# Rotary and distance attention on Trainium2: four score banks instead of three, scores two ahead, one A.V bank in the rotary core

## The diff under test

In the rotary core the score banks become 0, 1, 2 and 5 instead of 0, 1 and 2; bank 5 was the second A.V bank, so A.V keeps bank 4 alone. Scores are issued two units ahead instead of four (`ahead`), and A.V follows one step earlier (`lag` 0 instead of 1). In the distance core bank 5 joins the score banks too; there it was and is also the bank of the projection, which runs after the last unit. The relative attention keeps its three banks.

```diff
--- before.py
+++ after.py
@@ -1776,9 +1776,9 @@
             extra=lambda n, q: self.causal[:, (TB - 1 - q) * P:S],
             factor=lambda n: 1.0,
             v=lambda n, k: self.v[:, k, n * 64:n * 64 + 64], rows=rows, share=1,
-            banks=(0, 1, 2), turns=(3, 6), av=(4, 5), acts=lambda q, lane: lane == 1, lag=1,
-
-            weights=[self.wo[:, j, :] for j in range(self.PAIRS)], bias=None, ot=self.q, project=7, ahead=4, behind=1, late=5)
+            banks=(0, 1, 2, 5), turns=(3, 6), av=(4,), acts=lambda q, lane: lane == 1, lag=0,
+
+            weights=[self.wo[:, j, :] for j in range(self.PAIRS)], bias=None, ot=self.q, project=7, ahead=2, behind=1, late=5)
 
     def sync(self, eng):
         m, s = self.m, self.s
@@ -1890,7 +1890,7 @@
             extra=lambda n, q: self.const[:, n:n + 1].to_broadcast([P, S]),
             factor=lambda n: self.scale[:, n:n + 1],
             v=lambda n, k: values[:, k, n, :], rows=lambda n: slice(n // 4 * 32, n // 4 * 32 + 32), share=4,
-            banks=(0, 1, 2), turns=(3, 6, 7), av=(4,), acts=lambda q, lane: lane % 2 == 1, lag=0,
+            banks=(0, 1, 2, 5), turns=(3, 6, 7), av=(4,), acts=lambda q, lane: lane % 2 == 1, lag=0,
             weights=[m.mat("po")], bias="l3_bo", ot=ot, project=5, ahead=2, behind=1, late=3,
             sums=m.gates[3][:, 0:OWN * H], busy=0)
```

## The computation

```python
def _L1_attn_ref(x, wq, bq, wk, bk, wv, bv, wo, bo):      # "rotary": DK = DV = 64, causal
    q, k = _rope(q, k)
    scores = jnp.einsum('bhqd,bhkd->bhqk', q, k)
    scores = jnp.where(causal[None, None], -jnp.inf, scores)
    attn = jax.nn.softmax(scores / math.sqrt(DK), axis=-1)
    out = jnp.einsum('bhqk,bhkd->bhqd', attn, v)
    return out @ wo.T + bo

def _L3_attn_ref(x, W_qkv, b_qkv, W_proj, b_proj):        # "distance": head width 8, not causal
    qk = jnp.einsum('bhnd,bhmd->bhnm', q, k)
    sim = -ALPHA * (q_row_2[:, :, None, None] - 2.0 * qk + k_col_2[:, :, None, None]) / denom[:, :, None, None]
    attn = jax.nn.softmax(sim, axis=-1)
    weighted = jnp.einsum('bhnm,bhmd->bhnd', attn, v)
    return weighted @ W_proj + b_proj

x = x + 0.5 * _L0_ffn_ref(...); x = x + _L0_attn_ref(...); x = x + 0.5 * _L0_ffn_ref(...)
x = x + 0.5 * _L1_ffn_ref(...); x = x + _L1_attn_ref(...); x = x + 0.5 * _L1_ffn_ref(...)
x = x + 0.5 * _L2_ffn_ref(...); x = x + _L2_attn_ref(...); x = x + 0.5 * _L2_ffn_ref(...)
x = x + 0.5 * _L3_ffn_ref(...); x = x + _L3_attn_ref(...); x = x + 0.5 * _L3_ffn_ref(...)
```

## The kernel as it stood

| | |
|---|---|
| time, median | 984.91 us |
| profiled execution: its time, its span | 984.28 us, 982.4 us (slowest of 8 cores, 959.5 to 982.4) |
| busy over the span | TensorE 85%, VectorE 57%, ScalarE 44%, GpSimd 27% |
| TensorE in 352 to 438 us (rotary core) | 84.14 of 86.00 us busy, granted clock 0.94 |
| TensorE in 891 to 938 us (distance core) | 40.44 of 47.00 us busy, granted clock 0.84 |

### Profiler output for the unedited kernel

One profiled execution on the slowest core, in us unless ns is written; L12 is line 12 of the kernel. 1 busy time (PEld: TensorE's weight loads), 2 busy tenths in 40 slices (PEclk: granted clock), 3 DMA queues, 4 the chain that ended last, 5 costly groups with the idle time before them and its releaser, 6 DMA issues. The chain is left out here.

```text
span 982.4 us, 13711 instructions; the slowest of 8 cores (959.5 to 982.4 us)
## 1 busy us (share of the span) xinstructions
PE 831.2 (85%) x4549; PEld 585.1 (60%) x4549; DVE 557.9 (57%) x1407; ACT 430.3 (44%) x974; POOL 262.7 (27%) x305
## 2 busy tenths in 40 slices
PE   4867676785998999996998999879799988988968
PEld 2324444564784355565886675468667747844658
DVE  4454545553535755554446686564568857745754
ACT  2454445532760044454656662310276603225842
POOL 1011111201323533343326971031296400000000
PEclk9555666787899879997899999869689999975999
DMA  8398898704103200004105120100332011100001
GB/s 258 124 276 264 232 228 230 189 1 131 45 1 107 97 1 1 1 1 132 44 1 168 48 66 1 38 1 1 75 103 81 25 56 45 46 3 1 1 24 33
DMA packets 57254, 78.17 MB, mean 80 GB/s; under 512 B 5585, under 2 KB 41441, under 8 KB 56930
## 3 DMA queue, kind: packets, MB, share of 16 engines
q1 hardware_dynamic: 57186, 77.31, 27.2%
HBM read 57.25 MB, written 20.05 MB: 79 GB/s over the span
## 5 line engine op out<-in xcount | busy, mean ns | idle before, releaser
L75 PE MATMUL bank<-parts 128*128 128x512 f32 (+1 forms) x346 | 144.0, 416 | 25.6 <-ACT arena L599 9.5
L1286 PE MATMUL bank<-mats,arena 128*128 128x128 f32 x544 | 102.0, 332 | 42.9 <-ACT arena L1298 34.5
L79 PE MATMUL bank<-parts 128*128 128x512 f32 (+1 forms) x346 | 135.6, 392 | 0.0
L76 PE MATMUL bank<-parts 128*128 128x512 f32 (+1 forms) x346 | 135.6, 392 | 0.0
L1254 ACT ACTIVATE arena<-arena,small 128x512 f32<-128x512 f32 (+3 forms) x160 | 103.8, 650 | 67.2 <-DVE small L1241 67.0
L1286 PEld LDWEIGHTS bank<-mats,arena 128*128 128x128 f32 x544 | 72.2, 167 | 85.6 <-ACT arena L1298 49.0
L75 PEld LDWEIGHTS bank<-parts 128*128 128x128 f32 x346 | 68.1, 197 | 52.4 <-issue 22.9
L216 POOL TENSOR_TENSOR rstd<-var,mhalf 128x4 f32<-128x4 f32 (+1 forms) x15 | 14.5, 969 | 270.7 <-DVE var L202 270.7
L1241 DVE CUSTOM_DVE_ANT_0 arena<-bank,arena 128x512 f32<-128x512 f32 (+3 forms) x128 | 74.2, 582 | 19.3 <-PE bank L1228 14.6
L79 PEld LDWEIGHTS bank<-parts 128*128 128x128 f32 x346 | 67.8, 196 | 14.0 <-DVE parts L681 0.5
L76 PEld LDWEIGHTS bank<-parts 128*128 128x128 f32 x346 | 68.3, 198 | 10.7 <-issue 1.0
(11 more groups left out here) (315 smaller groups left out, 1567.1 us busy)
## 6 DMA issues: line engine op xcount, KB each, us to landing
shift<-arena SPq DMA_DIRECT2D x16, 1024.0 KB, 6.9
arena<-in_l_w SPq DMA_DIRECT2D x68, 192.0 KB, 4.3
arena<-in_l_w SPq DMA_DIRECT2D x16, 514.0 KB, 6.3
arena<-shift SPq DMA_DIRECT2D x24, 256.0 KB, 9.2
arena<-shift SPq DMA_DIRECT2D x8, 768.0 KB, 8.8
arena<-shift SPq DMA_DIRECT2D x8, 512.0 KB, 9.5
arena<-shift SPq DMA_DIRECT2D x4, 1024.0 KB, 9.6
arena<-in_l_w SPq DMA_DIRECT2D x9, 384.0 KB, 3.4
```

The lines of the kernel that those rows point to most:

```text
L75: pe.matmul(out, wh, xh, start=start, stop=False)
L76: pe.matmul(out, wl, xh, start=False, stop=False)
L79: return pe.matmul(out, wh, xl, start=False, stop=stop)
L1286: last = eng.transpose(bank[:, k * P:k * P + P], sc[:, k * P:k * P + P], self.m.mat("ident"))
```

## Expected

It took TensorE to bound the rotary core and a loop of waits, with no engine full, the distance core. 984.9 - 5.5 + 0.5 - 3.5 = 976.4, stated as 977 us, 8 in 10 between 969 and 984.

## Timing with the edit

Faster: a run takes 2.4% less time than it did.

The changed kernel takes 961.23 us (median) and is faster: 0.976 of the time before, 95% interval 0.9731 to 0.9788, some 24 us. One execution of each kernel was some 8% slower than its others (1037.6 us after, 1065.41 us before); the ratio leaves these two out, and the other three of the changed kernel have a median of 961.19 us. The profiled execution took 961.27 us with a span of 959.2 us.

| | before | after |
|---|---|---|
| rotary core | 95.3 to 101.5 us (95.3 or 95.4 on four cores) | 79.0 to 79.1 us |
| distance core | 48.8 to 49.2 us | 38.8 to 40.7 us |

The account below looks back on a forecast made before the run.

Parts of the forecast that it names:

- TensorE bounds the rotary core, and its waits for a score bank go.: Rotary core: TensorE, busy 84.14 of 86.00 us, is the bound; four banks and a lead of two remove its score-bank waits.
- The gain there is the lost time between start and start, 0.7 us for a group, 5.5 us in all; the scores themselves stay.: Rotary core: 0.37 us lost at the 384-wide pair, somewhat less at 512 and 256; 0.7 us a group, 5.5 us on eight.
- TensorE is busy for 84.14 of 86.00 us, so only waits can be removed.: Rotary core: with TensorE busy for 84.14 of 86.00 us, the change can remove only its wait for a score bank.
- The single A.V bank costs about 0.5 us.: Rotary core, seven changes of group: VectorE's 0.69 us copy must end before the next group's first A.V; 0.5 us lost in all.
- In the distance core the bank cuts the loop of reduction, second score, transposes, copy; 3.5 us.: Distance core: the fourth bank cuts this loop; a pair falls from 2.54 to 2.25 us on some 12 of 16, 3.5 us.
- ScalarE's bound of 2.18 us a pair: Distance core, loop cut: ScalarE bounds a pair at 2.54 - 0.36 = 2.18 us, VectorE at 2.03.
- Pairs at half the clock gain nothing, since TensorE bounds them.: Distance core, first pairs, while the clock is low: TensorE is the bound and there is no gain.

## Afterwards

### Why the prediction was wrong: right place, but a held product also lost its partner

The main cause of the measured gain (984.91 to 961.23 us, ratio 0.976) is that the two score products of a pair now run side by side on TensorE. They belong to two heads whose operands lie in different halves of the rows. Before, three score banks with scores issued four ahead kept the second product of the 384- and 512-wide pairs back until VectorE's reduction was done, 1.0 to 1.2 us after the first, so that it ran alone. Now both are let go at once: the 384-wide pair fell from 2.04 to 0.84 us, the 512-wide from 2.00 to 1.06 us, a group of the rotary core from 11.76 to 9.62 us, the core from 95.3 to 79.0 us. With both heads of the changed kernel put on the same half of the rows, so that nothing runs side by side, the pairs took 1.48 and 1.91 us and a group 11.75 us; the same edit on the kernel before gave 12.40 us. So 0.65 us of a group's 2.14 us is waiting that went, and 1.49 us is products side by side. The distance core adds 8 to 10 us, of which the larger part is a loop of waits that the fourth bank cut. The slowest core gained some 3.6 us more in the rotary core, since its clock had been low there before (98.9 us instead of 95.3).

The points of the prediction (977 us, 969 to 984; so an 8 us gain where 24 came):

- *TensorE bounds the rotary core, and its waits for a score bank go.* Right; the 0.29 us for which TensorE stood idle before the second 384-wide score is gone.
- *The gain there is the lost time between start and start, 0.7 us for a group, 5.5 us in all; the scores themselves stay.* This is the step that failed. The term was 16.3 us. It priced the wait as start distance minus one product (1.21 - 0.84 = 0.37 us) and took the second product's own 0.84 us as work that has to be paid. Side by side it costs nothing: the pair saves 1.20 us. With the rows shared, the change is worth 0.65 us for a group or 5.2 us, close to what had been predicted: the overlap was left out. That the waits alone came so close is in part luck, as the split was off: the 384-wide pair gave 0.56 us of it instead of 0.37, the 512-wide 0.09, and the 256-wide, which was taken to lose a little, nothing (0.63 us before, 0.64 after). The kernel before showed the overlap: its 256-wide pair (four instructions) was over in 0.63 us, while one 384-wide product alone took 0.84 us. Two 256-wide products one after the other take 1.06 us, as the same-rows runs measured.
- *TensorE is busy for 84.14 of 86.00 us, so only waits can be removed.* The busy time misled. At the full clock TensorE was busy for 68.38 of 70.00 us before with 498 instructions, and for 68.82 of 70.00 us after with 582. A product that runs alone counts as busy time just as two that share the array.
- *The single A.V bank costs about 0.5 us.* Nothing of it is seen: VectorE's copy out of it starts at 387.84 us and takes 0.68 us, and the next group's first A.V starts at 388.67 us, right behind the transposes; none of the core's A.V products waited for such a copy. With two A.V banks, three score banks and scores two ahead the core took 79.3 us, no less.
- *In the distance core the bank cuts the loop of reduction, second score, transposes, copy; 3.5 us.* The loop was right and the size was not: the core went from about 49 us to between 38.8 and 40.7 us, and this term was 8 to 10 us. At the full clock a pair fell from 2.54 to 1.95 us where 2.25 was expected. Of two pairs' 1.16 us, 0.84 us is the cut loop: with all heads on the same rows two pairs took 5.21 us before and 4.37 us after. The other 0.32 us is the side-by-side scores. ScalarE's bound of 2.18 us a pair, read as period minus the one idle time shown, was too high: a shorter gap before its copy was counted as work (0.25 us from the last sum to the copy before, 0.09 after). Now both ScalarE and VectorE run at 20.00 of 20.00 us with 1.95 us a pair.
- *Pairs at half the clock gain nothing, since TensorE bounds them.* Wrong for the same reason. On one core (core 0) at half clock the scores of a pair plus its transposes took 3.29 us before and 2.62 us after:

```profile
884.98 1.46 PE L1228 MATMUL bank<-parts 32*128 32x512 f32 x2
886.37 1.97 PE L1286 MATMUL bank<-mats,arena 128*128 128x128 f32 x8
```

```profile
870.45 0.79 PE L1228 MATMUL bank<-parts 32*128 32x512 f32 x2
871.17 1.97 PE L1286 MATMUL bank<-mats,arena 128*128 128x128 f32 x8
```

The first is the kernel before (the next pair starts at 888.27), the second the changed one (next at 873.07): the scores take 0.72 us instead of 1.39. The pair gained 0.67 us there, more than the 0.58 us of a pair at the full clock.

What the change needed was less than it did. Three score banks with scores issued two ahead took 79.3 us, four banks with scores four ahead 78.3 us; either edit without the other frees the pairs in the rotary core. (A.V's lag went with the lead in both; it was not tried by itself.) Why three banks and four ahead hold the pairs back can be followed in one place of the trace: the second 512-wide score waits for a reduction (weight load held until 396.35 us), VectorE reaches that reduction at 395.74 us, behind a copy at 395.13 us, and the copy had waited 1.44 us for transposes that TensorE issued behind the scores before. That this loop is the cause in every group is read from the order of the code; no run changed it alone.

### What to carry to other kernels

If two small products in different rows of TensorE are issued as a pair, look at when each is let go, not at how long the engine is busy. Here the second one came 1.21 us and 0.96 us after the first, and letting both go at once saved 1.20 and 0.94 us: the whole delay, not the delay less a product. In a trace, compare the time of a pair with that of a single product of the same width; the 384-wide pair took 2.04 us where one product took 0.84, so it had lost its partner, while the 256-wide pair of the same loop, with 0.63 us for both, had not. Then give the scores one more bank or issue them later, whichever is free: one of the two was enough here.

### What was not expected of the hardware

- Two fp32 products of 64 rows and 384 columns, on different halves, took 0.84 us to the next transposes, as one alone; on the same half 1.48 us. Four widths on different halves gave 0.42, 0.64, 0.84 and 1.06 us (128 to 512 columns), on the same half 0.64, 1.06, 1.48 and 1.91 us. The Trainium skill, "TensorE: Matmul & The Clock Gate", Part 3 (Packing small matmuls), says that small products given different tile positions run concurrently in the same array. The 384-wide pair agrees.
- The clock was not steady at the start of the rotary core: four of eight cores of the kernel before took 98.9 to 101.5 us instead of 95.3, with granted clock 0.62 in 356 to 366 us of one of them (1.2 GHz is 0.5), while all eight of the changed kernel had 79.0 or 79.1 us. With all heads of the distance core on the same rows one core stood at 0.50 from 874 to 884 us, with TensorE busy for all of it, and another had 0.90 from 872 to 882. In the one execution of the kernel before with same rows, four cores had 0.81 in 398 to 438 us. What decides it stays open.
